# Loading a context of 97 rows as 96 rows plus one

### What is the reference?

```python
# layer 0                                 x: 4 x 256 x 128, ctx: 4 x 256 x 96
h = layernorm(x); x = attention(h, h, wq, wk, wv, wo) + x      # 16 heads of 64
h = layernorm(x); x = attention(h, ctx, wq, wk, wv, wo) + x    # k and v from ctx
h = layernorm(x); x = (a * gelu(gate)) @ ff_w2 + ff_b2 + x
# layer 1: the same with 16 heads of 8, with biases on q, k and v:
k = ctx @ wk.T + bk                                            # wk.T: 96 rows
```

### What does the change do?

The context's transfer on ScalarE's queue takes the 96 rows only, and the row of ones comes as a transfer of one row in the late group of weights on SyncE's queue. The last k weights (wk1_ca, rows of 2 KB) are loaded as 96 rows, and their bias row by itself. The late group of weights counts six transfers in place of four, through the length of its list. DC is 96; c32 is the tile's rows 0 to 95.

```diff
-            "qkv1c": [(wk1_cas, wk1_ca), (wv1[1], wv1_ca), (wq1_cas, wq1_ca), (q1_bias, q1_bias_in)],
+            "qkv1c": [(wk1_cas[0:DC], wk1_ca[0:DC]), (wv1[1], wv1_ca), (wq1_cas, wq1_ca),
+                      (wk1_cas[DC:DC + 1], wk1_ca[DC:DC + 1]), (c32_ones[DC:DC + 1], ctx_in[DC:DC + 1]), (q1_bias, q1_bias_in)],
...
-                act.dma_start(c32_ones[:, :], ctx_in).then_inc(ctx_loaded, 16)
+                act.dma_start(c32, ctx_in[0:DC]).then_inc(ctx_loaded, 16)
```

### What did one profiled run look like?

How to read it: one execution, slowest core, us unless ns; L and a number is a source line. 1 busy time by engine, 2 the same in 40 slices (tenths; PEclk the granted TensorE clock), 3 DMA queues, 4 the chain that set the end, 5 groups by cost and what they waited for, 6 DMA issues and landing times.

```text
span 151.9 us, 3480 instructions; the slowest of 8 cores (147.9 to 151.9 us)
## 1 busy us (share of the span) xinstructions
PE 126.2 (83%) x1294; PEld 107.8 (71%) x1294; DVE 88.5 (58%) x239; ACT 81.0 (53%) x227; POOL 39.1 (26%) x55
## 2 busy tenths in 40 slices
PE   7973400499999999999999998999896798899963
PEld 7863000477688998889988897998785577678753
DVE  1541000168898845678856986925659717397630
ACT  3050000549989597998778967721272172217352
POOL 2430000470284561611633233401310000200030
PEclk9999555579999999999999999999999999999999
DMA  4999990391000000000000000000000000000000
GB/s 125 244 253 245 363 354 30 108 232 72 11 2 6 0 0 4 0 0 4 0 0 6 2 4 0 0 4 0 2 4 0 0 4 0 0 0 4 4 0 17
DMA packets 3548, 8.00 MB, mean 53 GB/s; under 512 B 390, under 2 KB 1351, under 8 KB 3404
## 3 DMA queue, kind: packets, MB, share of 16 engines
q1 hardware_dynamic: 3034, 6.94, 16.0%
q10 hardware_dynamic: 386, 0.45, 1.2%
q0 software_dynamic: 112, 0.39, 1.2%
HBM read 7.72 MB, written 0.07 MB: 51 GB/s over the span
## 4 chain that ended last, share of the span: by engine, by line
PE 67%; DMA 17%; DVE 7%; ACT 3%; issue 3%; POOL 1%; ACTq 1%; DVEq 0%
DMA c<-in_ctx 17%; PE bank L804 10%; PE bank L778 10%; PE bank L704 9%; PE bank L828 6%; PE bank L663 4%; PE bank L839 3%; DVE neg_max_part L1023 3%; PE bank L766 3%; PE bank L578 2%; PE bank L810 2%; PE bank L563 2%; PE bank L851 2%; PE bank L625 2%; PE bank L564 2%
## 5 line engine op out<-in xcount | busy, mean ns | idle before, releaser
L895 ACT ACTIVATE probs<-bank,neg_max 128x256 f32<-128x256 f32 x64 | 29.6, 484 | 2.6 <-DVE neg_max L1028 2.6
L539 POOL TENSOR_TENSOR probs<-probs,rd 128x512 f32<-128x512 f32 x21 | 21.6, 1042 | 31.2 <-DVE rd L1035 31.2
L1028 DVE TENSOR_REDUCE neg_max<-bank 128x2 f32<-128x512 f32 (+1 forms) x40 | 25.4, 681 | 2.4 <-PE bank L704 2.3
L512 POOL TENSOR_TENSOR rstd<-ve,half_neg 128x1 f32<-128x1 f32 (+1 forms) x9 | 5.3, 585 | 53.6 <-DVE ve L967 53.6
L778 PE MATMUL bank<-consts,probs 128*128 128x128 f32 x128 | 17.6, 275 | 0.0
L991 DVE SCALAR_TENSOR_TENSOR q_lo<-bank,q_hi 128x512 fp32r<-128x512 f32 x8 | 5.5, 686 | 18.3 <-ACT q_hi L873 18.2
L778 PEld LDWEIGHTS bank<-consts,probs 128*128 128x128 f32 x128 | 14.3, 141 | 2.0 <-issue 1.1
L804 PE MATMUL bank<-probsT,v 128*64 128x128 f32 x256 | 15.4, 275 | 0.0
L563 PE MATMUL bank<-h_hi,wqk_sa_hi 128*128 128x256 f32 x12 | 4.8, 399 | 12.5 <-DVE q_lo L991 11.7
L804 PEld LDWEIGHTS bank<-probsT,v 128*64 128x64 f32 x256 | 13.9, 137 | 1.1 <-issue 0.7
L919 ACT ACTIVATE probsT<-bank 128x512 f32<-128x512 f32 x16 | 8.8, 596 | 9.6 <-PE bank L766 8.0
(11 more groups left out here) (121 smaller groups left out, 264.4 us busy)
## 6 DMA issues: line engine op xcount, KB each, us to landing
wo_s<-in_wo SPq DMA_DIRECT2D x1, 1024.0 KB, 17.9
wqk_sa_f<-in_wqk_sa SPq DMA_DIRECT2D x3, 256.0 KB, 7.4
wv_sa_s<-in_wv_sa SPq DMA_DIRECT2D x1, 512.0 KB, 12.3
wq_ca_s<-in_wq_ca SPq DMA_DIRECT2D x1, 512.0 KB, 15.6
w_0s<-in_w SPq DMA_DIRECT2D x1, 512.0 KB, 15.3
wo_s<-in_wo SPq DMA_DIRECT2D x1, 512.0 KB, 10.4
w_1s<-in_w SPq DMA_DIRECT2D x2, 256.0 KB, 8.5
v<-in_wk_ca SPq DMA_DIRECT2D x1, 384.0 KB, 13.9
```

Source lines behind the costliest of these rows:

```text
L539: nc.gpsimd.tensor_tensor(probs[:, g % PROBS_SLOTS, :, :], probs[:, g % PROBS_SLOTS, :, :], rd[:, g % SLOTS, :].unsqueeze(2).to_broadcast( ...
L895: last = fn(probs[:, g % PROBS_SLOTS, j, :], score_bank_of(g)[:, j * S:(j + 1) * S], ACT.Exp, bias=neg_max[:, g % SLOTS, j:j + 1], accum_o ...
L1028: nc.vector.tensor_reduce(minus, scores, AX.X, ALU.max, negate=True).then_inc(max_done, 1)
```

### How long did it take before?

| | |
|---|---|
| median of 3 runs | 152.49 us (152.43 to 154.31) |
| profiled execution: time | 153.71 us |
| profiled execution: span of the slowest core (core 0) | 151.9 us |
| spans of the 8 cores | 147.9 to 151.9 us |
| TensorE busy | 126.2 us (83%) |
| VectorE, ScalarE, GpSimd busy | 88.5, 81.0, 39.1 us |
| share of the chain that ended last | TensorE 67%, DMA 17% (all of it c<-in_ctx) |
| granted TensorE clock, tenths, slices 0 to 12 | 9999555579999 |
| DMA engines busy, tenths, slices 0 to 9 | 4999990391 |

### What was predicted before the run?

The prediction took the kernel to be bound by a transfer, the context's 97 rows, that TensorE's work waits behind. Sum: 152.5 - 11.7 (wait) - 0.4 (earlier wv_sa_s) = 140.4 us, range 138.0 to 142.6.

### Faster or slower?

New time over old: 0.9003, so faster.

| | before | changed |
|---|---|---|
| median time of the runs | 152.81 us (4 runs) | 139.89 us (4 runs) |
| ratio to before | | 0.9003, 95% interval 0.889 to 0.9115 |
| profiled execution: time | 153.71 us | 137.50 us |
| profiled execution: span of the slowest core | 151.9 us (core 0) | 135.7 us (core 2) |
| spans of the 8 cores | 147.9 to 151.9 us | 133.8 to 135.7 us |

Two of the four runs of the changed kernel were disturbed by a lowered clock on some cores (141.66 and 152.12 us) and are left out of the ratio; the other two took 137.50 and 138.13 us. By the ratio the changed kernel takes 0.9003 x 152.81 = 137.6 us.

A forecast was written before the change was run, and what follows sets the result against it.

The forecast's parts named there:

- 97 rows on one engine, 96 spread: Context load on ScalarE's queue: 97 rows fall on one of 16 engines; 96 rows spread, landing by about 9 to 10 us.
- the 25.42 us: Time the context's 97 rows of 1 KB are under way before the change, landing at 27.08 us; size does not explain it.
- The wait that goes away, 11.7 us: TensorE's idle time from 17.04 to 28.78 us, behind its last value product, was to go: 11.7 us off.
- The product now at 28.78 starts at about 17.0: TensorE's next product after the value product starts at about 17.0 us, 11.7 us earlier, and everything behind slides with it.
- The engine freed of the context may bring wv_sa_s a little earlier, some 0.4 us: Wait for the value weights, before the value product at 15.01 us: shortened by some 0.4 us.
- The low clock ... is paid after 15 us instead, for about the same: TensorE's low clock, paid before in the first 4 us after 28.8, moves to after 15 us at about the same cost.
- The other side that was named, that sharing the engines with SyncE's 7 MB makes the 25 us whatever the row count: Context load: 25 us come from sharing engines, c_hi still waits, time stays 152.5 us; chance of slower 0.01, within 2% 0.04.

### Why the prediction had the cause right and three terms of the sum too small

The main cause of the measured outcome, 152.81 us before and 0.9003 of the time after: the context's 97 rows ran on a single DMA engine and landed 22 to 27 us into the kernel, and ScalarE's program order put the copy of it ahead of work that TensorE needed. TensorE stood still for 11.7 us on the slowest core. As 96 rows the context runs on sixteen engines and lands 7.3 us after its issue, before its copy is due. With the context's transfer alone changed the kernel took 138.58 us (ratio 0.892); with the last k weights' alone, 154.61 us (ratio 1.0048). Below, wv_sa_s is the 512 KB of value weights that SyncE loads, and the value product is TensorE's first use of them, just ahead of the 11.7 us.

- **97 rows on one engine, 96 spread: right.** The packet counts fit one closing packet an engine: 386 on ScalarE's queue with 97 rows, 400 with 96. With the context as 95 and 2 rows, the 97th row among them, the count was 392, which is five engines and two, and the ratio 0.9035. Five divides 95, and nothing larger up to 16 does. The Trainium skill, page "DMA: Bandwidth & Descriptors", section "Why a DMA increments its semaphore by 16 and not by 1", states the rule: the number of engines is the largest up to 16 that divides the slowest dimension of both sides, and each engine that takes part posts one completion. The counts of this case agree at 97, 96, 95, 2 and 1 rows.
- **How the 25.42 us come about on that engine: open.** The 97 rows of 1 KB took 25.42 / 97 = 0.26 us each from issue to landing, the time behind the 256 KB ahead of them included, against 7.3 us for all 96 rows when spread. The Trainium skill, page "DMA: Bandwidth & Descriptors", section "Queues, rings and completion order", says that an engine takes turns between the queues that have work for it; no run here had the context alone on the engine, so how much of the 0.26 us is waiting and turns and how much is the engine's own pace was not separated.
- **The wait that goes away, 11.7 us: right.** The changed kernel has no such wait. With 97 rows kept and only the copy moved back in the lists of ScalarE and VectorE, 153.98 us became 143.40: most of the gain came from this wait, and the rest did not come that way.
- **"The product now at 28.78 starts at about 17.0", the end of the value product: a step that failed, by 1.0 us.** It left the overlap of two products in a row at nothing. With no wait between them the next product starts 1.06 us after the start of a value product at 1.2 GHz, as measured with the copy moved back (16.64 to 17.70 us) and with wv_sa_s sent back behind other weights (15.19 to 16.25 us), and not after its 2.03 us: 0.97 us more to gain, without any change of the clock.
- **"The engine freed of the context may bring wv_sa_s a little earlier, some 0.4 us": the main step that failed.** It came 2.0 us earlier between the slowest cores (value product at 13.00 in place of 15.01 us) and 3.1 us on core 0. That the context is the reason is shown by one change at a time: with the context's transfer alone changed the value product started at 11.76 to 13.25 us on the eight cores, with the k weights' alone at 14.48 to 15.95 us. A transfer on sixteen engines has landed when the last of them is done, and one of them was also carrying 97 KB of context. The prediction named the mechanism and gave it a token size. The trace of before had a hint of the real one: at an even 0.26 us a row, some 50 KB of context (an estimate) passed through this engine before wv_sa_s was complete, beside its share of wv_sa_s, 512 / 16 = 32 KB. Other loads came earlier too: SyncE's three quarters of wqk_sa took 7.1 to 8.5 us before (the median of the three, by core) and 6.0 to 7.2 us after.
- **"The low clock ... is paid after 15 us instead, for about the same": another step that failed.** It was not paid at all; the granted clock was 1.00 throughout. Before, it was low on all eight cores when the 11.7 us wait ended: on one core it had fallen by the start of the value product, after the 2.45 us wait for wv_sa_s, on another during it, and on six only in the idle time behind it. The long wait went with the context's, and the wait for wv_sa_s shrank to 0.66 us on the slowest core and to nothing on five. The clock is 0.53 us in the value product and 0.95 us behind it, 1.5 us together. Whether it is paid hangs on the term above, and the prediction took the two as independent: with wv_sa_s sent back behind 384 KB of other weights the changed kernel went from 138.06 to 141.28 us, and five of its eight cores lost the clock. So the two terms together are worth about 3.2 us. In that kernel two cores that began the value product 0.2 us apart, one with the clock kept and one with it lost, ended 1.5 us apart.
- **The sum.** Forecast 140.4 us, with 138.0 as the low end; the ratio of 0.9003 gives 137.6 us. With 2.0 us for wv_sa_s, 1.5 us for the clock and 1.0 us for the overlap in place of 0.4, 0 and 0 the sum would have been 152.5 - 11.7 - 2.0 - 1.5 - 1.0 = 136.3 us, too low by 1.3 us in its turn. These terms come from the two profiled executions, whose spans fell by 16.2 us, while by the ratio the time fell by 15.2 us: the profiled execution before, 153.71 us, was itself 0.9 us above its median.
- **The other side that was named, that sharing the engines with SyncE's 7 MB makes the 25 us whatever the row count: fell.** The context without its row of ones landed on sixteen engines in 7.3 us among the same traffic.

### What carries over to other kernels?

Before a transfer is called large or small, count its outermost rows: 97 KB in a prime number of rows was slower than 512 KB in 128 rows, and it slowed the 512 KB as well. A transfer that lands far later than larger ones beside it is the sign. The DMA engines' row near one sixteenth is a sign only when the others have nothing left to move: here the 0.08 belonged to the 97-row k weights, while the context, which cost the time, was late among busy engines (a share of 1.02 with the k weights cured and the context not). Cutting off the odd row is the cure, and only the transfer that somebody waits for needs it. When a wait of TensorE shrinks, look whether the clock had fallen in it: here weights that came some 2 us earlier gave about 1.5 us more through the clock. And when a wait behind a product goes, the product's own tail is overlapped too, here by 1.0 us.

### What did the runs show of the hardware?

- A transfer of 97 rows on one engine also holds up the queue that issued it. SyncE's issues behind the 97-row k weights took 11.35 us (12.34 us with the context's transfer alone changed) in place of 2.0 to 2.6 us, and in the kernel before the DMA engines' share fell to 0.08 (29 GB/s) in a stretch in which the changed kernel moved 286 GB/s and the kernel with the k weights alone changed moved 312 GB/s. It cost nothing here, since the first of the loads behind it is used at 92 us. One row alone does not do this: the issues behind the bias row and the row of ones took 0.23 and 0.25 us.
- The clock, once lost, stayed low through all of the idle time (0.50 from 18 to 30 us) and came back only when work had: products ran from 28.78 us on, those of 256 columns took 0.41 us up to 31.3 us and 0.28 us from 32.18 us on. All of this is core 0 of the kernel before.
